# Issuing the first two weights at once and projecting three chunks piece by piece as they land

## The diff under test

Both first weights are issued before GpSimd waits for anything but its start, the tables after the first row's root. The rows use three buffers until row 8; rows 3 and 4 wait for the third piece of the K and of the V weight. Each piece of a weight has its own semaphore, and the projections of chunks 0 to 2 run four matmuls per landed piece, in five banks, in an interleaved order.

```diff
+def row_buffer(n):
+    return n % 3 if n < 9 else (n - 9) % 2
+def row_landed(n):
+    return sum(row_buffer(q) == row_buffer(n) for q in range(n + 1))
...
+    def proj_bank(j):
+        if j < 3:
+            return pP[(j + 2) % 3]
+        if j < 5:
+            return (pS, pO)[j - 3]
+        return pP[j % 3]
...
         def load_x(n):
-            if n >= 2:
-                e.wait_ge(s("ln1_normed"), n - 1)
+            if n >= 3:
+                e.wait_ge(s("ln1_normed"), n - 2)
+            if n == 3:
+                e.wait_ge(s("wk_landed2"), 16)
+            if n == 4:
+                e.wait_ge(s("wv_landed2"), 16)
...
-        e.wait_ge(s("small_landed"), 16)
-        e.wait_ge(s("tables_landed"), 16)
         for c in range(4):
             load_piece(wk_h, 0, c, WK[0], "wk_landed")
         for c in range(4):
             load_piece(wv_h, 0, c, WV[0], "wv_landed")
+        e.wait_ge(s("small_landed"), 16)
...
+        def project_piece(j, c, lhs, rhs):
+            for k in range(4 * c, 4 * c + 4):
+                mm = e.matmul(proj_bank(j)[:, :], lhs(k), rhs[:, quarter(k)], start=(k == 0), stop=(k == 15))
+            if c == 3:
+                mm.then_inc(s("proj_mm"), 1)
...
-        e.wait_ge(s("wk_landed"), 64)
+        def first(p, kind, c):
+            e.wait_ge(s(f"{'wv' if kind else 'wk'}_landed{c}"), 16)
+            e.wait_ge(s("ln1_placed"), 2 * (p + 1))
+            project_piece(ahead(0, p, kind), c, lambda k: xlna[:, of_chunk(k, p)], (WV if kind else WK)[0])
+
+        first(0, 0, 0)
+        first(0, 0, 1)
+        first(1, 0, 0)
+        first(1, 0, 1)
+        turn_normed("ln1", 2, xn[0])
+        for c in range(2, 4):
+            first(0, 0, c)
+            first(1, 0, c)
+        for c in range(4):
+            first(2, 0, c)
+        first(0, 1, 0)
+        first(1, 1, 0)
+        first(0, 1, 1)
+        first(1, 1, 1)
+        first(0, 1, 2)
+        first(1, 1, 2)
+        e.wait_ge(s("proj_vec"), VECTOR_READ[0])
+        e.wait_ge(s("proj_act"), SCALAR_READ[0])
+        first(2, 1, 0)
+        first(2, 1, 1)
+        turn_normed("ln1", 3, xn[1])
+        first(2, 1, 2)
         for p in range(3):
-            e.wait_ge(s("ln1_placed"), 2 * (p + 1))
-            project(ahead(0, p, 0), lambda k: xlna[:, of_chunk(k, p)], WK[0])
-            if p == 0:
-                turn_normed("ln1", 2, xn[0])
-        e.wait_ge(s("wv_landed"), 64)
-        for p in range(3):
-            project(ahead(0, p, 1), lambda k: xlna[:, of_chunk(k, p)], WV[0])
-            if p == 0:
-                turn_normed("ln1", 3, xn[1])
-            else:
-                add_to_state(0, p - 1)
+            first(p, 1, 3)
+        add_to_state(0, 0)
+        add_to_state(0, 1)
...
         e.dma_start(out=small[:, :], in_=small_h.ap()).then_inc(s("small_landed"), 16)
-        e.dma_start(out=tables[:, :], in_=tables_h.ap()).then_inc(s("tables_landed"), 16)
         e.wait_ge(s("eps_set"), 1)
         root("ln1", 0)
+        e.dma_start(out=tables[:, :], in_=tables_h.ap()).then_inc(s("tables_landed"), 16)
```

More of the change, by code:

```diff
@@ L268, in build_program @@
     WO = [xlna[:, 0:8192], xlna[:, 8192:16384], slotC[:, :], slotD[:, :]]
-    xland = [place(f"xland{i}", D, F32, 40960 + 8192 * i) for i in range(2)]
+    xland = [place(f"xland{i}", D, F32, at) for i, at in enumerate((40960, 49152, 32768))]
     xn = [place(f"xn{i}", D, BF16, 57344 + 4096 * i) for i in range(2)]
@@ L359, in load_x @@
         def load_x(n):
-            if n >= 2:
-                e.wait_ge(s("ln1_normed"), n - 1)
+            if n >= 3:
[4 more added lines that the diff above has]
+                e.wait_ge(s("wv_landed2"), 16)
             src = xa_h if n < 8 else x_h
-            e.dma_start(out=xland[n % 2][:, :], in_=src.ap()[n % 8 * 128:(n % 8 + 1) * 128, :]
-                        ).then_inc(s(f"x_landed{n % 2}"), 16)
+            e.dma_start(out=xland[row_buffer(n)][:, :], in_=src.ap()[n % 8 * 128:(n % 8 + 1) * 128, :]
+                        ).then_inc(s(f"x_landed{row_buffer(n)}"), 16)
         def load_tables(g):
@@ L426, in load_piece @@
             cut = slice(c * 2048, (c + 1) * 2048)
-            e.dma_start(out=dst[:, cut], in_=src.ap()[block][:, cut]).then_inc(s(name), 16)
+            e.dma_start(out=dst[:, cut], in_=src.ap()[block][:, cut]).then_inc(s(f"{name}{c}"), 16)
         def load_next(g, x):
@@ L444, in load_next @@
             if g == 3 and 4 <= x < 8:
-                load_piece(wo_h, 2, x - 4, WO[2], "wo_landed2")
+                load_piece(wo_h, 2, x - 4, WO[2], "wo2_landed")
             if g == 3 and 8 <= x < 12:
-                load_piece(wo_h, 3, x - 8, WO[3], "wo_landed3")
+                load_piece(wo_h, 3, x - 8, WO[3], "wo3_landed")
             if g == 3 and x == 8:
@@ L450, in load_next @@
             if g == 3 and 8 <= x < 12:
-                load_piece(wo_h, 0, x - 8, WO[0], "wo_landed0")
+                load_piece(wo_h, 0, x - 8, WO[0], "wo0_landed")
             if g == 3 and 12 <= x < 16:
-                load_piece(wo_h, 1, x - 12, WO[1], "wo_landed1")
+                load_piece(wo_h, 1, x - 12, WO[1], "wo1_landed")
         def rotate(n, j, dst):
@@ L530, in tensor_program, with project @@
     def tensor_program(e):
[L531 to L537, removed]
+        def project_piece(j, c, lhs, rhs):
[3 more added lines that the diff above has]
+                mm.then_inc(s("proj_mm"), 1)
+        def project(j, lhs, rhs, landed=None, upto=0):
+            if j >= 5:
+                e.wait_ge(s("proj_vec"), VECTOR_READ[j - 3 if j >= 8 else j - 5])
+                e.wait_ge(s("proj_act"), SCALAR_READ[j - 3 if j >= 8 else j - 5])
+            for c in range(4):
+                if landed:
+                    e.wait_ge(s(f"{landed}{c}"), upto)
+                project_piece(j, c, lhs, rhs)
         def turn_normed(tag, n, src):
@@ L586, in tensor_program @@
         turn_normed("ln1", 1, xn[1])
-        e.wait_ge(s("wk_landed"), 64)
-        for p in range(3):
-            e.wait_ge(s("ln1_placed"), 2 * (p + 1))
-            project(ahead(0, p, 0), lambda k: xlna[:, of_chunk(k, p)], WK[0])
-            if p == 0:
-                turn_normed("ln1", 2, xn[0])
-        e.wait_ge(s("wv_landed"), 64)
-        for p in range(3):
-            project(ahead(0, p, 1), lambda k: xlna[:, of_chunk(k, p)], WV[0])
-            if p == 0:
-                turn_normed("ln1", 3, xn[1])
-            else:
-                add_to_state(0, p - 1)
+        def first(p, kind, c):
[10 more added lines that the diff above has]
+            first(1, 0, c)
+        for c in range(4):
+            first(2, 0, c)
[11 more added lines that the diff above has]
+        first(2, 1, 2)
+        for p in range(3):
+            first(p, 1, 3)
+        add_to_state(0, 0)
+        add_to_state(0, 1)
         for g in range(4):
@@ L603, in tensor_program @@
                     e.wait_ge(s("ln1_placed"), 2 * (p + 1))
-                if p == 0:
-                    e.wait_ge(s("wk_landed"), 64 * (g + 1))
-                project(ahead(g, p, 0), lambda k: xlna[:, of_chunk(k, p)], WK[g])
+                project(ahead(g, p, 0), lambda k: xlna[:, of_chunk(k, p)], WK[g], "wk_landed" if p == 0 else None, 16 * (g + 1))
                 if g and p == 1:
@@ L612, in tensor_program @@
                     turn_normed("ln1", p + 1, xn[(p + 1) % 2])
-                if p == 0:
-                    e.wait_ge(s("wv_landed"), 64 * (g + 1))
-                project(ahead(g, p, 1), lambda k: xlna[:, of_chunk(k, p)], WV[g])
+                project(ahead(g, p, 1), lambda k: xlna[:, of_chunk(k, p)], WV[g], "wv_landed" if p == 0 else None, 16 * (g + 1))
                 if g and p == 0:
@@ L629, in tensor_program @@
                     turn_normed("ln1", 9 + m, xn[(9 + m) % 2])
-                if m == 0:
-                    e.wait_ge(s("wq_landed"), 64 * (g + 1))
-                project(own(g, m, 2), lambda k: xln[:, of_chunk(k, m)], WQ[g])
+                project(own(g, m, 2), lambda k: xln[:, of_chunk(k, m)], WQ[g], "wq_landed" if m == 0 else None, 16 * (g + 1))
                 if m >= 1:
@@ L637, in tensor_program @@
             for n in range(4):
-                if t == 0:
-                    e.wait_ge(s(f"wo_landed{n}"), 64)
                 if n == 0:
                     e.wait_ge(s("o_placed"), 16 * (24 + t + 1))
-                project(outward(t, n), lambda h: OT[:, o_cell(h, t)], WO[n])
+                project(outward(t, n), lambda h: OT[:, o_cell(h, t)], WO[n], f"wo{n}_landed" if t == 0 else None, 16)
                 if t == 0 and n == 1:
@@ L764, in pass_part @@
             e.wait_ge(s("proj_vec"), VECTOR_READ[j])
-            e.activation(out=passed_part(dst), in_=passed_part(pP[j % 3]), func=AF.Copy).then_inc(s("proj_act"), 1)
+            e.activation(out=passed_part(dst), in_=passed_part(proj_bank(j)), func=AF.Copy).then_inc(s("proj_act"), 1)
         def copy_v(j, i):
@@ L770, in copy_v @@
```

(24 more changed lines are left out.)

## What the kernel has to compute

```python
h = layernorm(x)
q, k, v = rotary(h @ Wq), rotary(h @ Wk), h @ Wv
# per head, over chunks of 128 tokens, r = exp(-slope):
out = (q * q_decay) @ kv + ((q @ k.T) * dmask) @ v
kv  = r**128 * kv + (k * k_decay).T @ v
x = x + rms_norm(out) @ Wo
h = layernorm(x)
x = x + fwht(silu(h @ W1.T) * (h @ W3.T)) @ W2.T     # fwht: Hadamard over 8192
```

## Where the time went without the edit

| | before |
|---|---|
| time, median of three | 2157.99 us |
| profiled execution: time / span of its slowest core | 2157.9 / 2156.3 us |
| TensorE busy | 2087.0 us (97%) |
| VectorE / ScalarE / GpSimd busy | 813.3 / 243.1 / 268.6 us |
| chain that ended last | PE 92%, DMA 5%, DVE 2%, issue 1% |
| spans of the 8 cores | 2144.9 to 2156.3 us |
| mean granted TensorE clock | 0.996 to 0.997 |

### One profiled run, no edit

How to read it: one execution, slowest core, us unless ns; L and a number is a source line. 1 busy time by engine, 2 the same in 40 slices (tenths; PEclk the granted TensorE clock), 3 DMA queues, 4 the chain that set the end, 5 groups by cost and what they waited for, 6 DMA issues and landing times.

```text
span 2156.3 us, 27955 instructions; the slowest of 8 cores (2144.9 to 2156.3 us)
## 1 busy us (share of the span) xinstructions
PE 2087.0 (97%) x10352; PEld 974.1 (45%) x10352; DVE 813.3 (38%) x1305; ACT 243.1 (11%) x370; POOL 268.6 (12%) x476
## 2 busy tenths in 40 slices
PE   3989999999999999999999999999999989999999
PEld 1445444444444444444444444444444434444444
DVE  3655334343245431121422134423322592343442
ACT  1222011010011111111111111111111000000000
POOL 1222333333331000000000000000000000000000
PEclk9999999999999999999999999999999999999999
DMA  8763532434554544444444444444444563666562
GB/s 190 177 150 69 94 70 53 89 62 78 83 93 124 165 145 88 78 72 75 75 73 79 70 78 71 76 76 72 78 69 78 175 196 121 193 173 213 171 213 78
DMA packets 114275, 236.26 MB, mean 110 GB/s; under 512 B 59104, under 2 KB 59232, under 8 KB 110048
## 3 DMA queue, kind: packets, MB, share of 16 engines
q0 software_dynamic: 27648, 100.68, 28.5%
q1 hardware_dynamic: 73824, 93.35, 14.8%
q10 hardware_dynamic: 12672, 40.46, 5.6%
HBM read 305.74 MB, written 16.78 MB: 150 GB/s over the span
## 4 chain that ended last, share of the span: by engine, by line
PE 92%; DMA 5%; DVE 2%; issue 1%; POOL 0%; ACT 0%; DVEq 0%; ACTq 0%; SPq 0%; POOLq 0%
PE pP L536 27%; PE pg L688 20%; PE pl L697 20%; PE p L704 19%; DMA qkT<-qtok 2%; DMA slotB<-wv_t 2%; PE pX L545 1%; PE pg L675 1%; PE pg L676 1%; DMA tables_s<-tables 1%; PE pA L581 1%; DMA xland<-xa 0%; PE pS L554 0%; DVE xln L1087 0%; DVE mom L887 0%
## 5 line engine op out<-in xcount | busy, mean ns | idle before, releaser
L688 PE MATMUL pg<-xln,wb 128*128 128x512 bf16 x2016 | 445.4, 379 | 0.0
L697 PE MATMUL pl<-xln,wb 128*128 128x512 bf16 x2016 | 445.4, 379 | 0.0
L704 PE MATMUL p<-wb,hid 128*128 128x512 bf16 x1856 | 404.4, 380 | 6.8 <-DVE hid L1069 4.0
L1098 DVE TENSOR_TENSOR htmp<-gsil,pl 128x1024 bf16<-128x1024 bf16 x64 | 78.2, 1221 | 655.9 <-PE pl L697 643.8
L688 PEld LDWEIGHTS pg<-xln,wb 128*128 128x128 bf16 x2016 | 197.3, 98 | 237.9
L697 PEld LDWEIGHTS pl<-xln,wb 128*128 128x128 bf16 x2016 | 197.3, 98 | 237.9
L704 PEld LDWEIGHTS p<-wb,hid 128*128 128x128 bf16 x1856 | 181.5, 98 | 228.6 <-issue 12.2
L1086 DVE TENSOR_TENSOR wb<-w2land 128x512 bf16<-128x512 f32 x128 | 88.1, 689 | 177.3 <-PE p L704 170.0
L864 ACT ACTIVATE gsil<-pg 128x1024 bf16<-128x1024 f32 x64 | 65.6, 1025 | 771.1 <-PE pg L688 771.1
L1068 DVE TENSOR_TENSOR hid<-hid 128x1024 bf16<-128x1024 bf16 x160 | 110.1, 688 | 9.7 <-ACT hid L856 0.2
L916 DVE TENSOR_TENSOR rotc<-pP,tables_s 128x256 f32<-128x256 f32 x96 | 40.6, 423 | 187.6 <-PE pP L536 187.4
(11 more groups left out here) (98 smaller groups left out, 1668.7 us busy)
## 6 DMA issues: line engine op xcount, KB each, us to landing
wb<-w_t POOLq DMA_DIRECT2D x128, 512.0 KB, 5.1
w2land<-w_t SPq DMA_DIRECT2D x128, 512.0 KB, 4.1
xland<-xa SPq DMA_DIRECT2D x8, 1024.0 KB, 10.0
xs<-x ACTq DMA_DIRECT2D x8, 1024.0 KB, 6.3
xp_s<-xs ACTq DMA_DIRECT2D x8, 1024.0 KB, 4.6
xland<-x ACTq DMA_DIRECT2D x6, 1024.0 KB, 6.4
xlna<-wo_t POOLq DMA_DIRECT2D x8, 512.0 KB, 7.4
xln<-xp_s ACTq DMA_DIRECT2D x16, 256.0 KB, 14.0
```

Source lines behind the costliest of these rows:

```text
L688: mm = e.matmul(pg[par][:, HALF[half]], wb1[par][:, k * 128:(k + 1) * 128], xln[:, col(k, half)], start=(k == 0), stop=(k == 15))
L697: mm = e.matmul(pl[par][:, HALF[half]], wb3[par][:, k * 128:(k + 1) * 128], xln[:, col(k, half)], start=(k == 0), stop=(k == 15))
L704: return e.matmul(p8[tc][:, :], hid[:, hs:hs + 128], w2_tile(mblk, d, p), start=(at == 0), stop=(at == 63))
L1098: e.tensor_mul(htmp[par][:, :], gsil[par][:, :], pl[par][:, :]).then_inc(s("gated"), 1)
```

## A guess before measuring

The prediction took TensorE to bound the kernel, with 92% of the chain of waits, and its idle start as what could be won. 2158 us less 14.5 (16 won, 1.5 given back) made 2143.5 us, range 2138 to 2151.

## On the chip

About level: a run takes 0.44% less time than it did.

| | before | after |
|---|---|---|
| time, median of eight runs | 2158.39 us | 2151.97 us |
| ratio, with its 95% interval | | 0.9956 (0.9942 to 0.997) |
| profiled execution: time / span of its slowest core | 2157.9 / 2156.3 us | 2153.92 / 2152.4 us |
| spans of the 8 cores, mean | 2150.6 us | 2142.0 us |

The ratio stands for 9.5 us of 2158, so for about 2148.5 us.

What follows compares the result with a forecast made beforehand.

Steps and rivals of the forecast that it cites:

- the early issue would fill the dead transfer time: At the kernel's start: issuing both weights ahead of the wait on the tables fills about 5 us of dead transfer time.
- V would be complete at about 46.5 us: At the start: the V weight has landed whole at about 46.5 us rather than 54.0.
- chunk 3 would start at about 50.5 us instead of 66.55: On TensorE: chunk 3 starts 16 us earlier, and everything behind it moves along.
- 4.0 us of work and waiting between V's end and chunk 3: On TensorE before chunk 3: twelve matmuls 2.7 us, state updates 0.8 us, about half a microsecond of waiting.
- the 1.5 us "taken off": Behind chunk 3's start: remaining rows and query weight must arrive within 8.3 us per chunk on busy engines; costs 1.5 us.
- row 4's delay as a gain: Before V's end: holding back row 4, 1 MB, until V's third piece has landed keeps about 4 us of transfers back.
- The way to no gain that was named: Weights crowd first rows, V ends near 54 us, rows 4 to 7 starve TensorE some 8 us; about 2158 us; same 0.07.

## Afterwards

### Why the prediction was nearly right, and where it was too high

The main cause of the outcome: both weights issued at the start and used piece by piece bring the K projection of chunk 3 forward by 14.1 us in the mean of the cores (65.33 to 51.21), and the next input row, row 4 (the 128 tokens of chunk 4, 1 MB), comes too late for that and takes 5.5 us back before chunk 4 (66.12 instead of 74.75). What is left, 9.2 us at the first own chunk, is the measured ratio of 0.9956, 9.5 us. The forecast was 14.5: 16 won at chunk 3 less 1.5 given back.

- That the early issue would fill the dead transfer time, and that V would be complete at about 46.5 us, held: on the profiled core V had landed at 44.3 us, 9.4 us earlier than before, and in the mean of the cores 7.8 us earlier (52.3 to 44.5), where 7.5 was forecast. With the late issue alone put back, chunk 3 came 3.2 us later and the first own chunk 2.7.
- That chunk 3 would start at about 50.5 us instead of 66.55 came true on the core that was read, 50.96, but in part by luck. The forecast put 4.0 us of work and waiting between V's end and chunk 3; it was 6.7, and V came 2.2 us sooner than forecast, so two misses nearly cancel. TensorE was behind the landings by then and never waited for V's last piece, so not V's end but TensorE's own work behind V's third piece, with 0.94 us of waiting for VectorE, set the start of chunk 3.
- On four of the eight cores, one of each neighbouring pair, chunk 3 had started at about 64.0 before the change, so the mean gain was 14.1 and not 16. One core's timeline was taken for all.
- The term that was mis-sized is the 1.5 us "taken off" for rows and query pieces arriving in a fuller stretch. It measured 5.5 us at chunk 4 and 4.9 at the first own chunk. On the profiled core it is a wait of 4.47 us ahead of the third state update and 2.6 us of transposes and matmuls at the lower clock behind it (1.91 and 5.38 us against 1.06 and 3.62), less 1.24 us of an old wait that went. The prediction counted row 4's delay as a gain, since it left the transfers to V, and not as a cost: the row, held for V's third piece, landed at 52.5 us, with 5.1 us on VectorE and ScalarE still ahead of it, when TensorE had nothing left to do from 54.6. Before the change it had landed at 42.5 us on this core and nothing waited for it.
- The cost hangs on row 4's way as a whole, on no single part of it. With its transfer cut to 16 of its 2048 columns (so that the result is another, and this is only a price) and its measuring put earlier, chunk 3 to chunk 4 took 9.2 us and the first own chunk came 5.4 us earlier. With only its wait moved off V, the row landed 9.2 us earlier but chunk 3 came 4.5 us later and chunk 4 1.6 us later. With only VectorE's order changed, 0.7 us was won; with the first four query pieces issued three chunks later, 2.1 us. The last two together were not tried.
- The two halves of the change overlap. Weights issued early but used whole already bring the first own chunk to 100.43, 7.9 of the 9.2 us; weights used piece by piece but issued late bring it to 101.85, 6.5 of them. The first reach chunk 3 so late (57.11) that row 4 has landed and only 0.39 us is waited; the second wait 4.0 to 5.1 us for its way. Both runs kept the three row buffers; what those bring was not tried by itself, and between chunk 4 and the first own chunk, where they matter, only 0.5 us was won.
- The way to no gain that was named, V still ending near 54 us and rows 4 to 7 starving TensorE, came true in its second half for row 4 alone.

The Trainium skill, in "DMA: Bandwidth & Descriptors", section "Issuing engines are not separate DMA queues", says that transfers started by different engines run on the same 16 DMA engines and interleave. The runs agree: with the query pieces, from GpSimd, out of the way, row 4, from SyncE, landed at 48.6 instead of 52.9 us in the mean, and the wait behind it fell from 4.47 to 2.25 us on the core shown.

### What to carry to other kernels

When an early wait is shortened, list every input that the next stages need and give each its own landing time and its own chain behind the landing; the one that the change delays is the first suspect for the new limit. Read more than one core for that: here half of them had 2.5 us less to win. Where two transfers shared full DMA engines, swapping their order did not pay in this kernel (the row 9.2 us earlier, chunk 4 1.6 us later); what helped was to take out bytes that were not yet needed (2.1 us). And an in-order engine that stops for a late input also holds back ready work behind it, so a wait shown against a cheap operation, here a state update of 0.68 us, should be followed to what that engine waited for.

### What the runs showed of the hardware

A wait can cost more than its length. After 4.47 us without matmuls the mean granted clock was 0.61 from 59.0 to 66.3 us, a mix of the two levels 1.2 and 2.4 GHz, and the work there took 2.6 us more; the clock was back at 1.00 from 66.3 us. A wait of 2.25 us was followed by slow matmuls on seven of eight cores of one kernel (4.32 us on the core shown, with row 4 ahead of V) and by full pace on seven of eight of another (3.62 us, with the query pieces later), so the length of the wait alone does not tell. The Trainium skill, in "TensorE: Matmul & The Clock Gate", section "HAM oscillation — how this bites in real kernels", says that a wait for a transfer can drop the clock so that the work behind it starts slow; the rows on the 4.47 us wait agree.
